# An attention and feed-forward block on eight cores: all five engines' written-out orders replaced, with the first low weight piece on GpSimd

## The chip, the cores and the metric

The kernel runs on one Trainium2 chip, on 8 cores at once. Every core holds 4 of the 32 batch entries and the same weights, and the cores don't talk to each other. The metric is the device time of the slowest core in microseconds. A profile shows one execution on that core: the busy time of the engines (PE is TensorE, DVE is VectorE, ACT is ScalarE, POOL is GpSimd, SP issues DMAs) and what each of them waited for.

## What is computed

Cut to what matters, for each batch entry of 256 tokens by 128 channels, with H = 8 heads of D = 64:

```
h = layernorm(x)
q, k, v = split((h @ Wqkv.T).reshape(T, 8, 3 * 64))
q, k = q + pe, k + pe                          # sinusoidal table
probs = softmax(causal(q @ k.T / 8))           # 256 x 256 for each head
x = x + layernorm((probs @ v) @ Wo.T)
y = layernorm(x)
x = x + layernorm(tanh(y @ weight @ aux_weight1 @ aux_weight2 + bias))
```

All inputs and outputs are float32.

## The kernel before

A core works on 4 batch entries b = 0 to 3, and on 4 pairs of heads for each: 16 units u = 4b + p. The chain of one unit goes through all engines:

- PE `make_qk(u)` (lines L949, L953, L958): queries and keys of two heads, as three products of a rounded high part and a low rest of x and of the weights. DVE `keep_qk(u)` adds the position table and moves them to SBUF.
- PE `make_scores(u)` (L975): matmuls with 64 rows of the array, both heads side by side. DVE `row_max(u)` (L684) adds the mask and finds the negative row maximum, ACT `exps(u)` (L326) the exponentials and their sums, DVE `invert_sums(u)` (L690) the reciprocals.
- `scale_probs(u)` multiplies by the reciprocals, on the engine that the table `SCALED_BY` names (POOL L524, DVE L697, ACT L335).
- PE `turn_probs(u)` (L986) transposes the probabilities in blocks of 64 by 64, `keep_turned(u)` (ACT L344, DVE L706) copies them to SBUF.
- PE `make_heads(u)` (L998) multiplies with the values, which `make_vals(b, t)` (L966 to L968) has made and `keep_vals` has copied. `keep_heads(u)` copies the result (ACT L349, DVE L711).

After the four units of an entry come `make_attn(b)` on PE (L923), `sum_squares(b)` on ACT (L359), `make_rstd("attn", b)` on POOL (L484), `make_x1(b)` on DVE (L724), `turn_y(b)` on PE (L1028), `keep_y(b)`, `make_ffn(b)` on PE, `add_bias(b)` on DVE (L745), `tanh(b)` on ACT (L373), and the last normalisation. The last entry, LAST = 3, goes in two tiles of 128 tokens. Ahead of all this stands the front of the pipeline: weights come in four pieces by DMA, `round_w(i)` on ACT (L299) makes the high part, `take_w_rest(i)` (POOL L473, DVE L572) the low rest. Piece 3, the value columns, is the last to be issued.

What sets the order: nothing is scheduled at run time. Each engine's block at the end of its function is a list of such calls, written out, and an engine runs its list strictly in order. Semaphores hold a call until its inputs exist, or until the PSUM bank that it writes has been read. The bank of each product is in a table (`QK_BANK`, `SCORES_BANK`, ...), the engine of each movable step in another (`SCALED_BY`, `HEADS_BY`, ...). PE's list holds explicit waits for the banks, such as `pe_eng.wait_ge(exps_done, 2)` ahead of `make_scores(2)`. The stretch of matmuls on `warm` at the start (L918) is filler.

Of the kernel before, what the change touches and what calls it, by code (L numbers as in the profile page):

```python
# [24 lines left out]
    "pool", "pool", "pool", "pool", "pool", "pool", "pool", "dve",  # L25
    "pool", "pool", "dve", "pool", "pool", "dve", "dve", "act",
# [3 lines left out]
    "act", "dve", "act", "act", "act", "act", "dve", "act",  # L30
)
HEADS_BY = (
    "dve", "act", "dve", "dve", "act", "dve", "act", "dve",
    "dve", "act", "dve", "dve", "act", "act", "dve", "dve",
# [12 lines left out]
SCORES_BANK = (4, 2, 2, 0, 2, 0, 2, 4, 2, 0, 2, 4, 0, 2, 0, 2)  # L47
TURNED_BANK = (0, 4, 4, 2, 0, 4, 0, 4, 4, 0, 4, 4, 2, 4, 2, 4)
HEADS_BANK = (6, 4, 5, 7, 6, 6, 5, 4, 7, 4, 5, 0, 6, 0, 3, 6)
VALS_BANK = (7, 4, 3, 7, 0, 7, 1, 6)  # L50
X_BANK = (1, 6, 6, 7)
FUSED_BANK = (2, 6)
ATTN_BANK = (7, 6, 7, 3, 4)
Y_BANK = (6, 0, 1, 0, 5)
FFN_BANK = (7, 0, 2, 3, 5)
# [23 lines left out]
def build_block(nc, x, w_qkv_t, w_o_t, w_ffn, bias, out, H):  # L79
# [6 lines left out]
    LAST = B - 1  # L86
# [14 lines left out]
    with ExitStack() as ctx:  # L101
# [54 lines left out]
        fused_kept = shared_sem("fused_kept", ("act", "dve"))  # L156
# [135 lines left out]
        def _(act):  # L292
# [101 lines left out]
            exps(2)  # L394
            exps(3)
            keep_vals(1, 0)
            keep_x_hi(2)
            keep_turned(0)
            keep_turned(1)
            exps(4)  # L400
            exps(5)
            keep_turned(2)
# [6 lines left out]
            keep_heads(1)  # L409
            exps(9)  # L410
            keep_turned(5)
            keep_turned(6)
            keep_heads(4)
            keep_turned(7)
            exps(10)
            exps(11)
            exps(12)
            keep_turned(8)
            sum_squares(0)
            exps(13)  # L420
            keep_fused(1)
            keep_heads(6)
            keep_y(0)
            keep_turned(10)
            exps(14)
            keep_turned(11)
            sum_squares(1)
            tanh(0)
            keep_vals(3, 0)
            exps(15)  # L430
            keep_heads(9)
            keep_turned(12)
            keep_turned(13)
            keep_vals(3, 1)
            keep_y(1)
            scale_probs(15)
            sum_squares(2)
            tanh(1)
            keep_turned(15)
            keep_heads(12)  # L440
# [803 lines left out]
```

## Time and profile before

| what | before |
|---|---|
| median of three timed runs | 76.73 us (76.58 to 76.94) |
| the profiled execution | 77.07 us, of which 75.3 us between the first and the last instruction of its slowest core, core 4 |
| the other cores' spans in it | 74.4 to 75.2 us (core 6: 74.4 us) |
| PE busy | 66.8 us (89%), 692 matmuls |
| DVE busy | 61.5 us (82%) |
| ACT busy | 55.9 us (74%) |
| POOL busy | 40.4 us (54%) |
| mean granted clock of PE, core 4 | 0.982 |

A busy share is a mean over stages with different limits. What counts is which engine's wait ended last in a stage. In a list of the chain, each line is a piece of time on the engine that the end of the program was then waiting for.

### The profile page before, as it was taken

What the parts mean: (1) busy time and instruction counts of PE and PEld (TensorE: products, weight loads), DVE (VectorE), ACT (ScalarE), POOL (GpSimd) and SP (SyncE); (2) the same over time, 40 slices, a digit from 0 to 9 for tenths busy, and PEclk for the clock granted to TensorE, in tenths of its full rate; (3) what the DMA queues carried; (4) which work ended last, traced back from release to release, by engine and by line L of the source; (5) the groups of instructions that cost most, each with busy time, mean ns of one, the idle gap of its engine ahead of it and who ended that gap; (6) DMA issues with size and microseconds to landing.
All of it is one profiled execution on the core that took longest, in us unless ns stands there. A gap on an engine that the chain in (4) does not pass through costs nothing.

```text
span 75.3 us, 2104 instructions; the slowest of 8 cores (74.4 to 75.3 us)
## 1 busy us (share of the span) xinstructions
PE 66.8 (89%) x692; PEld 55.7 (74%) x692; DVE 61.5 (82%) x273; ACT 55.9 (74%) x212; POOL 40.4 (54%) x64
## 2 busy tenths in 40 slices
PE   4958995999999999999999999999999999997200
PEld 3736884789888998767988997889867898794100
DVE  0074699989969999999989979989959639869980
ACT  3415329989899997999898999556997999236540
POOL 3142568699935959924049404729030843363860
PEclk9999999999999999999999999999999999999975
DMA  0768870000000000000000000000000002002004
GB/s 0 157 183 216 279 231 19 4 9 0 4 0 0 0 9 0 0 0 0 0 9 4 0 0 0 13 0 0 4 0 0 9 0 70 0 9 70 0 0 139
DMA packets 4027, 2.71 MB, mean 36 GB/s; under 512 B 432, under 2 KB 3760, under 8 KB 4016
## 3 DMA queue, kind: packets, MB, share of 16 engines
q1 hardware_dynamic: 3728, 2.49, 11.9%
q8 instruction: 6, 0.10, 0.5%
q10 hardware_dynamic: 288, 0.08, 0.5%
q14 instruction: 5, 0.04, 0.2%
HBM read 2.04 MB, written 0.52 MB: 34 GB/s over the span
## 4 chain that ended last, share of the span: by engine, by line
PE 71%; DMA 9%; DVE 6%; SPq 4%; POOL 2%; issue 2%; ACT 1%; DVEq 0%
PE banks L998 15%; PE banks L975 14%; PE banks L923 11%; PE banks L986 10%; DMA w_raw<-in_w_qkv_t 9%; PE banks L949 5%; PE banks L953 4%; PE banks L958 4%; PE banks L966 3%; PE banks L967 2%; PE banks L968 2%; SPq L269 2%; POOL w_lo L473 2%; DVE all_stats L608 2%; DVE ffn L745 1%
## 5 line engine op out<-in xcount | busy, mean ns | idle before, releaser
L326 ACT ACTIVATE probs<-banks,neg_max 128x256 f32<-128x256 f32 x64 | 26.2, 443 | 1.5 <-DVE neg_max L684 1.5
L684 DVE CUSTOM_DVE_ANT_0 banks<-banks,mask 128x256 f32<-128x256 f32 x64 | 20.8, 388 | 1.3 <-PE banks L975 1.1
L524 POOL TENSOR_TENSOR probs<-probs,inv_sum 128x512 f32<-128x512 f32 (+1 forms) x22 | 17.6, 829 | 4.5 <-DVE inv_sum L690 4.4
L326 ACT ACTIVATION_READ_ACCUMULATOR probs<-banks,neg_max 128x1 f32 x64 | 14.5, 227 | 0.0
L975 PE MATMUL banks<-qk 64*128 64x256 f32 (+1 forms) x128 | 13.2, 338 | 0.0
L344 ACT COPY pt<-banks 128x512 f32<-128x512 f32 (+1 forms) x28 | 11.9, 494 | 1.4 <-PE banks L986 1.4
L975 PEld LDWEIGHTS banks<-qk 64*128 64x128 f32 x128 | 10.7, 187 | 1.6 <-issue 0.2
L672 DVE TENSOR_TENSOR qk<-banks,pe 128x512 f32<-128x512 f32 x16 | 10.6, 679 | 1.5 <-PE banks L958 1.5
L998 PE MATMUL banks<-pt,vals 128*64 128x256 f32 (+1 forms) x128 | 11.4, 330 | 0.0
L998 PEld LDWEIGHTS banks<-pt,vals 128*64 128x64 f32 x128 | 8.0, 137 | 3.1 <-issue 0.4
L684 DVE DVE_READ_ACCUMULATOR2_ANT neg_max<- 128x1 f32 x64 | 9.0, 141 | 0.0
L986 PE MATMUL banks<-ident,probs 64*128 64x64 f32 x192 | 8.4, 227 | 0.0
L986 PEld LDWEIGHTS banks<-ident,probs 64*128 64x128 f32 x192 | 7.2, 138 | 1.2 <-issue 0.5
L923 PE MATMUL banks<-wo,heads_t 128*128 128x128 f32 x64 | 8.0, 276 | 0.0
L923 PEld LDWEIGHTS banks<-wo,heads_t 128*128 128x128 f32 x64 | 7.5, 192 | 0.2 <-issue 0.2
L484 POOL TENSOR_TENSOR attn_rstd<-attn_moments,half_power 128x2 f32<-128x2 f32 (+1 forms) x5 | 3.2, 636 | 8.1 <-ACT ffn_th L359 8.1
L949 PE MATMUL banks<-xt_hi,w_hi 128*128 128x256 f32 x32 | 7.1, 304 | 0.1
L953 PE MATMUL banks<-xt_lo,w_hi 128*128 128x256 f32 x32 | 6.5, 283 | 0.0
L958 PE MATMUL banks<-xt_hi,w_lo 128*128 128x256 f32 x32 | 6.3, 279 | 0.0
L949 PEld LDWEIGHTS banks<-xt_hi,w_hi 128*128 128x128 f32 x32 | 5.0, 188 | 1.2 <-ACT xt_hi L308 0.4
L484 POOL TENSOR_TENSOR y_rstd<-y_moments,half_power 128x2 f32<-128x2 f32 (+1 forms) x5 | 3.5, 712 | 4.3 <-DVE y_moments L615 4.3
L918 PE MATMUL banks<-warm 128*128 128x256 bf16 x24 | 4.7, 368 | 1.0 <-POOL warm L457 1.0
(84 smaller groups left out, 115.5 us busy)
## 6 DMA issues: line engine op xcount, KB each, us to landing
x_in<-in_x SPq DMA_DIRECT2D x4, 128.0 KB, 5.9
w_raw<-in_w_qkv_t SPq DMA_DIRECT2D x2, 256.0 KB, 5.9
out_x<-x SPq DMA_DIRECT2D x3, 128.0 KB, 1.9
w_raw<-in_w_qkv_t SPq DMA_DIRECT2D x2, 128.0 KB, 3.5
wo<-in_w_o_t SPq DMA_DIRECT2D x1, 256.0 KB, 6.8
w_ffn_sb<-in_w_ffn SPq DMA_DIRECT2D x1, 192.0 KB, 6.7
pe<-pe_table SPq DMA_DIRECT2D x1, 128.0 KB, 4.2
mask<-causal_mask SPq DMA_DIRECT2D x1, 64.0 KB, 4.9
```

The lines of the kernel that those rows point to most:

```text
L326: ins = nc.scalar.activation(some[:, h, lo:hi], scores_place(u, h)[:, lo:hi], ACT.Exp, bias=neg_max[:, u, i:i + 1], scale=-1.0, accum_out= ...
L344: ins = nc.scalar.copy(to, source)
L524: ins = nc.gpsimd.tensor_tensor(some, some, inv, ALU.mult)
L672: nc.vector.tensor_tensor(qk[u][:, :, :], qk_place(u).rearrange("p (a t) -> p a t", a=2), pe[:, :].unsqueeze(1).to_broadcast([P, 2, T]), A ...
L684: ins = nc.vector.tensor_tensor_reduce(some, some, mask[:, t * P:2 * P], -SCALE, HIGHEST, ALU.add, ALU.min, neg_max[:, u, i:i + 1])
L923: return mm(to, lhs, rhs, **flags)
L949: mm(to, w_hi[:, f], xt_hi[b][:, :], start=(a == 0), stop=False, skip_group_check=True)
L953: mm(to, w_hi[:, f], xt_lo[b][:, :], start=False, stop=False, skip_group_check=True)
L958: ins = mm(to, w_lo[:, f], xt_hi[b][:, :], start=False, stop=True, skip_group_check=True)
L975: ins = mm(scores_place(u, h)[:, at:at + keys], qk[u][r, 0, q_lo:q_lo + P], qk[u][r, 1, 0:keys], start=(at == 0), stop=True, skip_group_ch ...
L986: ins = nc.tensor.transpose(turned_place(u, f)[:, n * D:(n + 1) * D], some[r, h, lo:lo + P], ident[r, r])
L998: ins = mm(to[h * D:(h + 1) * D, :], vals[b][:, s, f:f + D], rhs[slot][:, h, :], start=(s == 0), stop=(s == 1))
```

## The change

The lists of all five engines are written in another order, and the tables of engines and banks have other entries. In `SCALED_BY`, 15 of 16 scalings are on POOL (11 before), one on DVE (4 before) and none on ACT (1 before). ACT copies 15 turned units (14 before) and 5 head results (6 before), DVE 12 (11 before). The low rest of weight piece 0 is made on POOL and that of piece 1 on DVE, which was the other way round. The copy of x's high part of entry 2, that of the second fused weight, that of entry 1's y and `center_first` go from ACT or POOL to DVE; `center_ffn(LAST, 0)` goes from DVE to ACT. `make_out(0)` and `make_out(1)` swap POOL and DVE. The normalisation of x stays where it was (`XN_BY`). The number of matmuls is unchanged, 692.

The core of the diff:

```diff
 SCALED_BY = (
-    "pool", "pool", "pool", "pool", "pool", "pool", "pool", "dve",
-    "pool", "pool", "dve", "pool", "pool", "dve", "dve", "act",
+    "pool", "pool", "pool", "pool", "pool", "pool", "pool", "pool",
+    "pool", "pool", "pool", "pool", "pool", "dve", "pool", "pool",
 )
...
-W_LO_BY = ("dve", "pool", "pool", "pool")
-X_HI_BY = ("act", "act", "act", "dve")
+W_LO_BY = ("pool", "dve", "pool", "pool")
+X_HI_BY = ("act", "act", "dve", "dve")
 XN_BY = ("none", "pool", "pool", "pool")
-FUSED_BY = ("dve", "act")
-Y_BY = ("act", "act", "act", "act", "act")
+FUSED_BY = ("dve", "dve")
+Y_BY = ("act", "dve", "act", "act", "act")
 FFN_NORM_BY = ("dve", "dve", "none")
-CENTERED_BY = ("none", "none", "act", "dve", "act")
-OUT_BY = ("pool", "dve", "dve")
-QK_BANK = (4, 3, 0, 1, 6, 5, 4, 7, 6, 7, 1, 6, 7, 6, 6, 2)
+CENTERED_BY = ("none", "none", "act", "act", "act")
+OUT_BY = ("dve", "pool", "dve")
+QK_BANK = (5, 3, 2, 7, 5, 6, 7, 6, 6, 5, 0, 7, 7, 1, 2, 5)
...
-X_BANK = (1, 6, 6, 7)
+X_BANK = (5, 7, 7, 6)
...
             make_ident()
             make_rstd("x", 0)
-            take_w_rest(1)
+            take_w_rest(0)
             take_w_rest(2)
...
             norm_x_first()
-            take_w_rest(0)
             keep_x_lo(0)
+            take_w_rest(1)
             keep_qk(0)
...
             row_max(0)
-            sum_first()
+            keep_qk(2)
             row_max(1)
-            keep_qk(2)
             keep_qk(3)
...
             keep_qk(11)
             row_max(7)
+            row_max(8)
+            keep_heads(0)
+            invert_sums(6)
+            keep_heads(1)
+            keep_heads(2)
...
             warm_up(3, 6)
+            pe_eng.wait_ge(x_lo_kept, 1)
             make_qk(0)
             warm_up(2, 6)
             make_qk(1)
...
             make_qk(3)
+            make_scores(2)
             make_vals(0, 0)
             pe_eng.wait_ge(exps_done, 1)
             make_vals(0, 1)
...
             make_heads(2)
+            pe_eng.wait_ge(heads_kept["dve"], 1)
+            turn_x(3)
+            pe_eng.wait_ge(heads_kept["dve"], 2)
             make_scores(9)
...
             make_heads(11)
...
+            make_ffn(0)
...
             turn_y(1)
+            make_vals(3, 0)
...
+            make_vals(3, 1)
+            pe_eng.wait_ge(exps_done, 16)
+            make_ffn(1)
+            pe_eng.wait_ge(ffn_finished, 1)
             make_attn(2)
-            make_ffn(1)
...
```

What moves, at three places. The first is PE's list where the first values are made; `qk2` are the queries and keys of unit 2, and L966 to L968 the three products of `make_vals(0, 0)`.

```order
 L949 MATMUL banks<-xt_hi0,w_hi 128x256 x2
 L953 MATMUL banks<-xt_lo0,w_hi 128x256 x2
 L958 MATMUL banks<-xt_hi0,w_lo 128x256 x2
+L975 MATMUL banks<-qk2 128x256 x2
+L975 MATMUL banks<-qk2 128x128 x2
 L966 MATMUL banks<-w_hi,xt_hi0 128x512
 L967 MATMUL banks<-w_lo,xt_hi0 128x512
 L968 MATMUL banks<-w_hi,xt_lo0 128x512
```

The scores of unit 2 stand between the last queries and keys of entry 0 and its first values; before, they stood behind both values and the turned x of entry 1.

The second is PE's list after the heads of entry 2 (`vals2`): `wf,yt1` is `make_ffn(1)`, `wo,heads_t2` is `make_attn(2)`, `x11` the turned y of entry 1, and the rows on `w_hi` and `w_lo` the values of entry 3.

```order
 L966 MATMUL banks<-w_hi,xt_hi3 128x512
 L967 MATMUL banks<-w_lo,xt_hi3 128x512
 L968 MATMUL banks<-w_hi,xt_lo3 128x512
-L1028 MATMUL banks<-ident,x11 128x128 x2
+L966 MATMUL banks<-w_hi,xt_hi3 128x512
+L967 MATMUL banks<-w_lo,xt_hi3 128x512
+L968 MATMUL banks<-w_hi,xt_lo3 128x512
+L923 MATMUL banks<-wf,yt1 128x128 x2
 L923 MATMUL banks<-wo,heads_t2 128x128 x8
-L923 MATMUL banks<-wf,yt1 128x128 x2
+L986 MATMUL banks<-ident,probs5 128x64 x12
 L986 MATMUL banks<-ident,probs6 128x64 x12
```

`make_ffn(1)` now stands ahead of `make_attn(2)`, behind both values of entry 3; before, it stood behind `make_attn(2)`.

The third is ACT's list at the same time of the program: `ffn_th1` is `tanh(1)`, `vals3` are the copies of entry 3's values, `ffn_th2` is `sum_squares(2)`, `pt01` and `pt11` the copy of a turned unit, and `probs7` a scaling.

```order
+L373 ACTIVATE ffn_th1<-ffn1 128x256
+L316 COPY vals3<-banks 128x512 x2
+L359 ACTIVATE ffn_th2,attn_moments<-banks,eps_root 128x128 x2
 L344 COPY pt01<-banks 128x512
 L344 COPY pt11<-banks 128x256
-L316 COPY vals3<-banks 128x512
-L366 COPY yt1<-banks 128x256
-L335 ACTIVATE probs7<-probs7,inv_sum 128x256 x2
-L335 ACTIVATE probs7<-probs7,inv_sum 128x128 x2
-L359 ACTIVATE ffn_th2,attn_moments<-banks,eps_root 128x128 x2
-L373 ACTIVATE ffn_th1<-ffn1 128x256
```

`tanh(1)` stands ahead of both copies of entry 3's values, of `sum_squares(2)` and of the copies of units 13 to 15. Before, it stood behind the copy of unit 13, the second copy of the values and `sum_squares(2)`, with the copy of unit 15 right behind it.

## Rows read from the trace of the kernel before

**Rows 1.** Waits of PE on core 4: waited for, us in total, times, longest.
```profile
PE banks L966 <- POOL w_lo L473: 0.8, 1, 0.8
```
**Rows 2.** Chain that ended last: start us, us, what.
```profile
11.55 1.29 POOL w_lo L473
...
14.83 1.51 PE banks L975 x16
16.33 0.43 PE banks L949 x2
16.76 0.23 PE banks L953 x2
...
21.15 1.53 PE banks L975 x16
...
24.28 0.52 PE banks L986 x12
24.80 0.71 PE banks L975 x8
...
29.74 0.37 PE banks L986 x12
...
38.47 0.42 PE banks L949 x2
...
50.01 1.36 PE banks L975 x16
...
66.63 0.47 ACT ffn_th L359 x2
```
**Rows 3.** Spans and granted clock, core 6.
```profile
core 6: 74.4 us, clock 0.985
```
**Rows 4.** Timeline of PE, core 4: start us, us, what.
```profile
12.97 0.47 PE L966 MATMUL banks<-w_hi,xt_hi 128*128 128x512 f32 x1 [0.84 <-POOL w_lo L473]
...
62.67 2.82 PE L998 MATMUL banks<-pt,vals 128*64 128x256 f32 x32
```
**Rows 5.** Timeline of PE, core 6.
```profile
12.00 0.47 PE L966 MATMUL banks<-w_hi,xt_hi 128*128 128x512 f32 x1 [0.29 <-POOL w_lo L473]
...
61.77 2.82 PE L998 MATMUL banks<-pt,vals 128*64 128x256 f32 x32
```
**Rows 6.** Timeline of PE at the first queries and keys, core 4.
```profile
6.67 0.50 PE L949 MATMUL banks<-xt_hi,w_hi 128*128 128x256 f32 x2
7.13 0.51 PE L953 MATMUL banks<-xt_lo,w_hi 128*128 128x256 f32 x2
```
**Rows 7.** Groups of POOL, from the page and by shape: busy us, mean ns.
```profile
L524 POOL TENSOR_TENSOR probs<-probs,inv_sum 128x512 f32<-128x512 f32 (+1 forms) x22 | 17.6, 829 | 4.5 <-DVE inv_sum L690 4.4
...
L473 POOL TENSOR_TENSOR w_lo<-w_raw,w_hi 128x256 fp32r<-128x256 f32 x1 | 0.7, 735 | 1.7 <-ACT w_hi L299 1.7
```
**Rows 8.** Timeline of DVE at three places, core 4.
```profile
33.07 0.41 DVE L711 COPY heads_t<-banks 128x256 f32<-128x256 f32 x1
...
55.92 0.61 DVE L724 SCALAR_TENSOR_TENSOR x<-banks,attn_rstd,x_in 128x128 f32<-128x128 f32 x2 [0.82 <-POOL attn_rstd L484]
...
61.96 0.61 DVE L745 SCALAR_TENSOR_TENSOR ffn<-banks,y_rstd,bias_rows 128x128 f32<-128x128 f32 x2 [0.95 <-PE banks L923]
```
**Rows 9.** Timeline of ACT, core 4.
```profile
15.13 1.08 ACT L316 COPY vals<-banks 128x512 f32<-128x512 f32 x2
...
58.23 1.63 ACT L344 COPY pt<-banks 128x512 f32<-128x512 f32 x4 [0.55 <-PE banks L986]
...
61.85 0.40 ACT L359 ACTIVATE ffn_th<-banks,eps_root 128x128 f32<-128x128 f32 x1
...
62.60 0.42 ACT L373 ACTIVATE ffn_th<-ffn 128x256 f32<-128x256 f32 x1
```
**Rows 10.** Timeline of ACT and POOL at the end, core 4.
```profile
71.25 1.15 ACT L379 ACTIVATE ffn_n<-ffn_th,ffn_moments 128x128 f32<-128x128 f32 x3
...
70.73 1.98 POOL L484 TENSOR_TENSOR ffn_rstd<-ffn_moments,half_power 128x2 f32<-128x2 f32 x3 [0.20 <-DVE ffn_moments L615]
```

More of the change, by code:

```diff
@@ L450, in _ @@
             center_ffn(2)
+            center_ffn(LAST, 0)
             center_ffn(LAST, 1)
@@ L534, in _ @@
             scale_probs(0)
+            scale_probs(1)
             make_rstd("x", 2)
             norm_x(2)
-            scale_probs(1)
             scale_probs(2)
@@ L829, in _ @@
             keep_x_hi(3)
-            row_max(8)
+            keep_x_lo(3)
+            row_max(9)
             invert_sums(7)
-            keep_x_lo(3)
-            keep_heads(0)
-            row_max(9)
-            mean_wo()
-            keep_heads(2)
-            scale_probs(7)
+            row_max(10)
+            invert_sums(8)
+            invert_sums(9)
             keep_heads(3)
-            invert_sums(8)
-            row_max(10)
-            invert_sums(9)
-            mean_first()
+            keep_fused(0)
@@ L843, in _ @@
             keep_qk(12)
+            keep_heads(4)
+            invert_sums(10)
+            row_max(11)
             keep_qk(13)
-            row_max(11)
-            invert_sums(10)
+            keep_fused(1)
+            keep_qk(14)
             row_max(12)
-            keep_fused(0)
-            scale_probs(10)
-            keep_qk(14)
+            invert_sums(11)
+            keep_turned(9)
+            invert_sums(12)
             row_max(13)
-            keep_heads(5)
-            invert_sums(11)
+            keep_qk(15)
@@ L868, in _ @@
-            make_x1(1)
-            keep_heads(8)
-            stats_y(1)
-            keep_heads(10)
+            invert_sums(14)
+            keep_heads(8)
+            make_x1(1)
+            keep_heads(9)
+            keep_heads(10)
+            stats_y(1)
+            add_bias(0)
+            invert_sums(15)
+            keep_y(1)
+            take_moments("y", 1)
             stats_ffn(0)
-            keep_heads(11)
-            take_moments("y", 1)
-            invert_sums(15)
-            scale_probs(14)
@@ L904, in _ @@
             stats_ffn(LAST, 1)
-            center_ffn(LAST, 0)
             take_moments("ffn", LAST, 1)
@@ L1166, in _ @@
-            turn_probs(11)
-            pe_eng.wait_ge(vals_kept["dve"], 2)
-            make_ffn(0)
-            make_attn(1)
-            pe_eng.wait_ge(exps_done, 15)
-            make_vals(3, 0)
-            pe_eng.wait_ge(ffn_finished, 1)
+            pe_eng.wait_ge(qk_kept, 16)
+            turn_probs(10)
+            pe_eng.wait_ge(exps_done, 14)
+            turn_probs(11)
+            pe_eng.wait_ge(heads_kept["act"], 2)
+            make_scores(14)
+            make_attn(1)
+            pe_eng.wait_ge(pt_kept["act"], 10)
```

272 lines of the change are left out of this document (130 added, 142 removed).

## The prediction, made before the changed kernel ran

> **What bounds the kernel now.** I read the chain that ended last first, in order of time. From 12.97 us it is PE alone, piece after piece, until ACT takes the tail over at 66.63 us [rows 2, 4]: 53.7 of 75.3 us. Then the waits of PE: ahead of that stretch it stood idle once, 0.8 us, for POOL's low rest of the last weight piece [rows 1], which POOL began at 11.55 us when the piece had landed and ACT had rounded it [rows 2]. Then the other cores of the same execution, to see whether PE really is the bound or other engines would have held it anyway. On core 6 the same piece landed earlier: its PE idled 0.29 us and began the first values at 12.00 us, 0.97 us ahead of core 4. Fifty microseconds on, at the last heads, it stands at 61.77 against 62.67 us, still 0.90 us ahead [rows 2, 4, 5], and its span is 74.4 us [rows 3]. So a microsecond at the front of PE's stretch comes out at the end almost whole, and nothing else in the stretch hides one. The reader is to see that busy shares of 82% for DVE or 74% for ACT don't matter until their new lists make PE wait.
>
> Within that stretch PE's time is not only its matmuls. It uses four shapes of the array: all 128 rows and columns (products with weights), 64 rows (scores), 64 by 64 (turning the probabilities), and 64 columns (heads). Three products behind scores start with a piece of 0.43 us where the next of the same size takes 0.23 us: a change into the wide shape costs 0.20 us. Turning behind wide products takes 0.52 us and behind scores 0.37 us: 0.15 us, and nothing. Scores behind turning take 0.71 us for one unit and 1.36 us for two, so 0.65 us for the second, and 0.06 us for the change; two units behind wide products take 1.51 us, so 0.15 us for that change [rows 2].
>
> **The change part by part.** The sum is made against the profiled execution, 77.07 us with its 1.77 us outside the span. It lies 0.34 us above the median, and I come back to that.
>
> The idle of PE: `make_scores(2)` now stands between the last queries and keys of entry 0 and the first values, and `keep_qk(2)` moves ahead of `row_max(1)` on DVE to feed it. The scores need 0.65 us plus two changes of shape, and 0.84 us (12.13 to 12.97 us) are idle [rows 4], so what PE does there was to be done later anyhow: -0.84 us on core 4, and -0.29 us where the piece lands as on core 6. The first values also no longer start from standstill, with 0.47 us instead of the 0.23 us of a running product [rows 2, 4]: -0.24 us. How it stays late: if the piece lands more than some 0.3 us after core 4's landing, PE waits again.
>
> The first queries and keys: bank 5 holds both the turned x of entry 0 (`X_BANK`) and the result of unit 0 (`QK_BANK`), so PE must wait for `keep_x_lo(0)` before it may write. Now it began at 6.67 us, and waited for the low part until 7.13 us for its second pair [rows 6]. In the new order the first pair, 0.23 us, starts at 7.13 us too: +0.23 us, and everything behind it is that much later. The low rest of piece 0 on POOL takes 0.73 us [rows 7] and starts at about 6.1 us as DVE's did, so it is done near 6.9 us, ahead of the third pair at 7.6 us; DVE makes piece 1 while PE works on unit 0. Both cost nothing; if POOL came 0.7 us later, unit 0 would wait for it.
>
> Changes of shape, counted from the two orders without the filler: 37 before, 45 after. Into the wide shape 11 become 12 (+0.20), wide to scores 4 become 5 (+0.15), wide to turning 6 become 5 (-0.15), turning to scores 6 become 9 (+0.18), scores to turning 4 become 6 (nothing). Two more go into heads from scores or wide products, which no row prices; the nearest are 0 and 0.20 us, and I take 0.05 us each, since heads behind other work show no long first piece. Sum +0.48 us; bounds 0.38 and 0.78 us.
>
> A rule speaks against such a cheap sum. The Trainium skill, "TensorEngine Tiling (Array Packing)", Key Properties, says that changing the tiling mode, not only the tile, drains TensorE. By it each of the eight additional changes would pay; the rows agree for 0.20 us into the wide shape and 0.15 us out of it, and not for the 0.37 us of turning behind scores [rows 2]. By the rule at its dearest row the sum would have +1.6 us here.
>
> Waits of before that go: PE's second queries and keys of entry 3 start with 0.42 us right behind the same kind of product, where 0.23 us is due [rows 2]: 0.19 us of waiting for a bank that ACT's copy of heads was to free. The new order leaves that bank to others. Scores of units 4 and 5 took 1.53 us behind turning, where 1.36 us is due: 0.17 us. Together -0.36 us; bounds 0 and -0.5 us, as more such may hide in pieces that I have no second of.
>
> Waits that come: `turn_x(3)` and `make_scores(9)` now wait for DVE's `keep_heads(0)` and `keep_heads(1)`. Before, DVE came to `keep_heads(0)` at 33.07 us [rows 8], having done the same maxima and copies but for some four tenths of a microsecond; less PE's lead I put it at 32.2 to 32.6 us, while PE is through `make_heads(2)` at about 32.3 us. A near tie: +0.2 us, as one missed tie cost 0.19 us. What is queued behind on PE is everything. The second is at the end, where `make_heads(13)` to `make_heads(15)` follow ACT's copies one by one: +0.1 us. Bounds 0 and 0.6 us (three ties missed).
>
> Off the path: POOL takes four scalings more. One costs 17.6 / 11 = 1.6 us [rows 7], so 6.4 us; POOL was busy 54% of the span. The three scalings that leave DVE, and the one that leaves ACT, free these engines, which pays only through the waits above. Those on POOL hold turning up only where the reciprocal comes late; I see `scale_probs(15)` nearest, done half a microsecond ahead of `turn_probs(15)`. The tail keeps its length: `center_ffn(LAST, 0)` leaves DVE, but ACT's three centring pieces filled 71.25 to 72.40 us and a fourth of 0.38 us ends at 72.8 us, and POOL's three powers end at 72.71 us [rows 10]; the last output step waits for both. Nothing, with 0.2 us either way.
>
> Sum on core 4: -0.84 - 0.24 + 0.23 + 0.48 - 0.36 + 0.30 = -0.43 us, so 76.6 us for that execution. With core 6's landing the first term is -0.29 us and the sum +0.12 us: 74.4 + 0.12 + 1.77 = 76.3 us. The median run lies between (its slowest core had a landing less late), and after the change its cores lie between 76.3 and 76.6 us. I take 76.4 us.
>
> **The rivals.** A, the forecast, 76.1 to 76.7 us.
>
> B: PE's near ties are missed more often, three more at 0.19 us each: 77.0 us. For it: an order whose engines are all more than half busy has many of them. Against it: before, only two such waits can be found in 54 us.
>
> C, slower: ACT's late list becomes the bound. `tanh(1)` now stands ahead of both copies of entry 3's values, `sum_squares(2)` and three copies of turned units. From its start to `make_heads(15)` ACT needs 0.42 + 1.08 + 2 x 0.40 + 1.5 x 1.63 = 4.75 us [rows 9]. Before, `make_heads(15)` started at 62.67 + 3 x 0.69 = 64.7 us (four heads from 62.67 us on in 2.82 us) [rows 4], so `tanh(1)` must begin by 60.0 us, or the end comes later than before; each tenth beyond costs a tenth. Before it began at 62.60 us, behind an `add_bias(1)` that had idled 0.95 us for PE [rows 8, 9], because `make_ffn(1)` stood behind `make_attn(2)`. Now it stands ahead of it, and from `make_x1(1)`, at 55.92 us before [rows 8], DVE has some 3.5 us of short calls to `add_bias(1)`: with a lead of half a microsecond 58.9 us, and `tanh(1)` at 59.5 us, 0.5 us in time. If only the idle of 0.95 us goes, it is 61.65 us and the end 1.7 us later, 78.4 us; halfway, 60.85 us and 77.6 us. The steps between are on five engines, and a late one is not caught up.
>
> D: both ties hold, and more of before's small waits go, 0.5 us in all: 75.9 us. For it: DVE loses three scalings and ACT one.
>
> E: every change of shape is dear, 8 x 0.20 = 1.6 us instead of 0.48 us: 77.5 us. Against it the 0.37 us of turning behind scores.
>
> **How the numbers follow.** A 0.46, D 0.23, B 0.11, C 0.16, E 0.04. 0.5% of 76.73 us is 0.38 us, about what can be told from no change here. Of A about half lies below 76.35 us: faster 0.24 + 0.23 = 0.47. Same 0.22 + 0.11 = 0.33. Slower 0.16 + 0.04 = 0.20. The range must reach D and B and leave out C's and E's prices: 75.6 to 77.2 us; for A alone 76.1 to 76.7 us.
>
> **What would show it.** No idle ahead of the first values, with the scores of unit 2 there, and PE unbroken to the last heads; the first pair of unit 0 behind `keep_x_lo(0)`; 45 changes of shape with the four prices above; `turn_x(3)` and `make_scores(9)` within 0.3 us of DVE's copies; `tanh(1)` before 60 us. Wrong, if PE shows idle over 0.5 us after 13 us, above all ahead of the last heads, or if cores with early and late weights no longer differ at the end by what they differ at the front.

## The result, and the profile after

| | before | after |
|---|---|---|
| median | 76.75 us (76.58 to 76.94, 4 runs) | 77.78 us (77.55 to 78.77, 4 runs) |
| ratio to before | | 1.0123, 95% interval 1.0086 to 1.016 |
| span of the slowest core, mean | 74.96 us (16 later runs) | 75.63 us (3 runs) |
| time outside that span, mean | 1.82 us (the same 16) | 2.07 us (3 runs) |

The changed kernel is slower by 1.2%, at 77.78 us, where 76.4 us and at most 77.2 us was forecast. Some 0.7 us of the loss lies inside the spans and 0.25 us outside. Executions in which the cores of a die, or a single core, took some 1 us or more longer than the others are left out of the ratios; where an experiment had few others, its remaining cores are read instead.

The page of the changed kernel, from its first lines (busy time by engine, then the clock in 40 slices), and the spans of three of its cores:

```profile
PE 68.3 (89%) x692; PEld 57.2 (74%) x692; DVE 60.4 (79%) x269; ACT 54.7 (71%) x207; POOL 45.7 (59%) x71
...
PEclk9998579999999999999999999999999999999996
```
```profile
core 2: 76.8 us, clock 0.968
...
core 4: 75.2 us, clock 0.982
...
core 6: 75.1 us, clock 0.986
```

DVE and ACT are less busy than before and POOL more, as the tables say, and the time is longer. The page shows core 2, whose clock fell to half in the fifth slice; that is a matter of its own, and all that follows is read from core 4. The waits of PE and its timeline at the first values, which answer to [rows 1, 4, 6] (columns of the first: waited for, us in total, times, longest; of the second: start, us, what, idle ahead):

```profile
PE banks L949 <- DVE xt_lo L661: 0.6, 1, 0.6
```
```profile
5.20 0.41 PE L938 MATMUL banks<-ident,xn 128*128 128x128 f32 x2 [0.43 <-DVE xn L645]
...
6.53 0.51 PE L949 MATMUL banks<-xt_hi,w_hi 128*128 128x256 f32 x2 [0.59 <-DVE xt_lo L661]
...
11.84 0.92 PE L975 MATMUL banks<-qk 64*128 64x256 f32 x8
12.70 0.50 PE L966 MATMUL banks<-w_hi,xt_hi 128*128 128x512 f32 x1
...
62.14 3.12 PE L998 MATMUL banks<-pt,vals 128*64 128x256 f32 x32
```

The wait for the last weight piece is gone, and the scores of unit 2 stand where it was. A wait for the low part of x stands ahead of the first queries and keys. The last four heads take 3.12 us, where [rows 4, 5] have 2.82 us. Two traces have no common zero: on core 4 the first turned x (L938) starts at 5.20 us here, and 0.60 us later in before:

```profile
5.80 0.41 PE L938 MATMUL banks<-ident,xn 128*128 128x128 f32 x2 [0.96 <-DVE xn L645]
```

So the table gives where PE stands in us behind its first turned x (start of the piece named, the first part of it where a piece has two; core 6 of before had its weights early, core 4 late):

| PE starts | before, core 6 | before, core 4 | after, core 4 |
|---|---|---|---|
| scores of unit 0 | 2.94 | 2.95 | 3.18 |
| first values | 6.62 | 7.17 | 7.50 |
| scores of unit 3 | 9.24 | 9.71 | 9.31 |
| last attention product | 59.18 | 59.66 | 59.99 |
| last feed-forward product | 63.77 | 64.25 | 64.70 |
| end of the span | 69.05 | 69.48 | 69.97 |

Up to the scores of unit 3 it went as forecast, within 0.1 us. From there to the last attention product before takes 49.94 or 49.95 us, whatever the weights did, and the changed kernel 50.68 us: 0.74 us more, where the forecast had 0.07 us. That is the main miss, and the first question for the experiments. (About 0.1 us of it is a matter of where the mark lies: the change of shape into scores stands ahead of the scores of unit 2 in before, and behind the mark in the changed kernel.)

### The profile page after: what moved, and what is told of

It reads as the page before. It is cut to its first block, busy times and chain, and to the rows that moved or that the text cites. A ratio compares the mean times of both kernels' runs of the same rounds, so it can differ in the third digit from the quotient of the medians.

```text
span 76.8 us, 2102 instructions; the slowest of 8 cores (75.1 to 76.8 us)
## 1 busy us (share of the span) xinstructions
PE 68.3 (89%) x692; PEld 57.2 (74%) x692; DVE 60.4 (79%) x269; ACT 54.7 (71%) x207; POOL 45.7 (59%) x71
## 4 chain that ended last, share of the span: by engine, by line
PE 76%; DVE 10%; DMA 4%; ACT 2%; issue 2%; POOL 2%; DVEq 1%
PE banks L998 15%; PE banks L975 14%; PE banks L923 11%; PE banks L986 9%; PE banks L949 6%; PE banks L953 5%; PE banks L958 5%; DMA x_in<-in_x 4%; PE banks L966 3%; PE banks L967 2%; PE banks L968 2%; DVE qk L672 2%; PE banks L938 2%; DVE all_stats L608 1%; DVE ffn L745 1%
## 5 line engine op out<-in xcount | busy, mean ns | idle before, releaser
L521 POOL TENSOR_TENSOR probs<-probs,inv_sum 128x512 f32<-128x512 f32 (+1 forms) x30 | 24.0, 826 | 7.5 <-DVE inv_sum L690 7.5
L344 ACT COPY pt<-banks 128x512 f32<-128x512 f32 (+1 forms) x30 | 12.7, 497 | 2.8 <-PE banks L986 2.6
L975 PE MATMUL banks<-qk 64*128 64x256 f32 (+1 forms) x128 | 14.1, 344 | 0.1
L998 PE MATMUL banks<-pt,vals 128*64 128x256 f32 (+1 forms) x128 | 12.0, 332 | 0.0
L949 PE MATMUL banks<-xt_hi,w_hi 128*128 128x256 f32 x32 | 7.8, 327 | 0.6 <-DVE xt_lo L661 0.6
L958 PE MATMUL banks<-xt_hi,w_lo 128*128 128x256 f32 x32 | 6.8, 296 | 0.0
L958 PEld LDWEIGHTS banks<-xt_hi,w_lo 128*128 128x128 f32 x32 | 5.4, 206 | 0.0
```

The lines of the kernel that those rows point to most:

```text
L344: ins = nc.scalar.copy(to, source)
L521: ins = nc.gpsimd.tensor_tensor(some, some, inv, ALU.mult)
L949: mm(to, w_hi[:, f], xt_hi[b][:, :], start=(a == 0), stop=False, skip_group_check=True)
L958: ins = mm(to, w_lo[:, f], xt_hi[b][:, :], start=False, stop=True, skip_group_check=True)
L975: ins = mm(scores_place(u, h)[:, at:at + keys], qk[u][r, 0, q_lo:q_lo + P], qk[u][r, 1, 0:keys], start=(at == 0), stop=True, skip_group_ch ...
L998: ins = mm(to[h * D:(h + 1) * D, :], vals[b][:, s, f:f + D], rhs[slot][:, h, :], start=(s == 0), stop=(s == 1))
```

## The experiments

The theory under test, N, is that PE is the bound and that its losses add up along its list: waits and changes of the array's shape. Its rival K is that the idle time at the start makes the clock fall; L says that the landing of the weights is what decides.

**1. What a change of shape costs.** The kernel before, with groups of matmuls appended to PE's list; the banks that they write are read by nobody.

```
+            for k, kind in enumerate("QSHQTFTQFQHFSFHSTHTSQTFQFHTQSTSHFTHQHSFSQ"):
+                for n in range(3):
+                    price_of(kind, 3 * k + n)
```

> The kernel before, with 126 groups of products appended to PE's list behind the last feed-forward product, without waits between them: queries and keys (Q), scores (S), turning (T), heads (H), and fp32 products of the full array as in the attention output (F), three groups of a kind at a time, so that each of the 20 changes from one kind to another occurs twice. Their results go to banks that nobody reads. The price of a change X to Y is the time from the start of the last X to the start of the second Y, less one steady group of X and one of Y. Theory N as priced in the prediction: into Q or F 0.20 us, Q to S and Q to T 0.15, T to S 0.06, S to T 0.00, into H 0.05, and then the changes of shape explain +0.48 us of the miss and the rest must be waits. Rival N2 (the shapes were under-priced; read from the places where the two traces part): Q to S 0.27, T or Q to H 0.15 to 0.20, H to F 0.20, the others as N; the eight additional changes then cost 0.8 us or more. Rival E (every change drains the array for the same time): all 20 within 0.05 us of each other, at about 0.20 us. Time some 70 us above before, which says nothing by itself.

The timeline of PE on core 0, some of the blocks of three groups (L1215 is Q, L1218 F, L1223 S, L1229 T, L1233 H; the shape of the array stands behind MATMUL):

```profile
103.48 2.23 PE L1223 MATMUL banks<-qk 64*128 64x256 f32 x24
105.54 1.28 PE L1229 MATMUL banks<-ident,probs 64*128 64x64 f32 x36
106.76 2.17 PE L1233 MATMUL banks<-pt,vals 128*64 128x256 f32 x24
108.86 1.33 PE L1229 MATMUL banks<-ident,probs 64*128 64x64 f32 x36
110.03 2.18 PE L1223 MATMUL banks<-qk 64*128 64x256 f32 x24
112.14 2.37 PE L1215 MATMUL banks<-xt_hi,w_hi 128*128 128x256 f32 x18
114.44 1.33 PE L1229 MATMUL banks<-ident,probs 64*128 64x64 f32 x36
115.70 2.95 PE L1218 MATMUL banks<-wo,heads_t 128*128 128x128 f32 x24
...
131.10 1.28 PE L1229 MATMUL banks<-ident,probs 64*128 64x64 f32 x36
132.22 2.19 PE L1223 MATMUL banks<-qk 64*128 64x256 f32 x24
```

Each block lasts from its start to the next one's. A turning group takes 0.373 us, measured inside a block, so three take 1.12 us: the block between two blocks of scores lasts 1.12 us (131.10 to 132.22 us), the one between scores and heads 1.22 us (105.54 to 106.76 us), the one between wide products 1.26 us (114.44 to 115.70 us). The first and the last group of a block thus carry a part each of the changes on its two sides. From the starts of the single groups come the prices, in us, both occurrences of each within 0.01 us:

```
from \ to    Q      F      S      T      H
Q            -    -0.01   0.19   0.14   0.15
F           0.01    -     0.20   0.14   0.14
S           0.20   0.20    -    -0.01   0.15
T           0.20   0.20   0.05    -     0.15
H           0.21   0.20   0.20   0.15    -
```

Neither N nor E as written: the changes into heads cost 0.15 us and not 0.05 us, the others that N priced are within 0.05 us of its prices, and the 20 are far from equal. The rows also show what sets them apart: scores and turning run in the same shape, `64*128`, and moving between them costs 0.00 and 0.05 us, whereas every move between `128*128`, `64*128` and `128*64` costs 0.14 to 0.21 us. The Trainium skill, "TensorEngine Tiling (Array Packing)", Key Properties, says that changing the tiling mode, and not merely the tile, drains TensorE. The measured table agrees, with 0.14 to 0.21 us for each such change and 0.05 us or less without one. With these prices the changes of shape of the two lists, 37 and 45, come to 4.98 and 5.66 us: +0.68 us, of which the two additional ones into heads are 0.30 us. Of the eight more, five are between turning and scores and cost 0.13 us together.

**2. The wait ahead of the first queries and keys.** Taken out of the changed kernel by another bank for the turned x of entry 0, and put into the kernel before by itself.

```
-X_BANK = (5, 7, 7, 6)
+X_BANK = (1, 7, 7, 6)
-            pe_eng.wait_ge(x_lo_kept, 1)
             make_qk(0)
```

> The changed kernel with the turned x of entry 0 in bank 1 instead of bank 5, so that PE need not wait for the low part before the first queries and keys. Theory N (the loss is a sum of new PE waits and changes of shape): the idle of 0.59 us ahead of the first queries and keys goes, the first scores start 2.94 us after the first turned x instead of 3.18, and all behind it is 0.24 us earlier: 77.5 us against 77.8 for the changed kernel. Rival K (that idle lets PE's clock fall on a core now and then, and the slowest core sets the time): no core shows a granted clock below 1.0 between 6 and 10 us any more, and the time comes within 0.3 us of the kernel before, 76.8 to 77.0 us.

> The kernel before with one line of the change alone: PE waits for the low part of entry 0 ahead of the first queries and keys, which nothing there needs. Theory N: 0.24 us more at the front, of which cores with a late weight piece lose nothing, as they idle later anyway: 76.8 to 77.0 us. Rival K: in some executions one core is over 1 us longer, with its clock at half speed between 6 and 10 us, and the median is 77.3 us or more.

In bank1 the scores of unit 0 start at 2.93 us behind the first turned x and the last attention product at 59.71 to 59.72 us (cores 1, 2 and 5; 59.92 to 60.02 us on six cores of the changed kernel): -0.26 us, kept that far. In before_wait it is 3.17 us and 59.41 to 59.43 us (cores 0 and 7): +0.24 us. So the wait costs what was forecast, 0.23 us, and it is passed on whole. The idle time ahead of the first values does not swallow it: on core 0 of before_wait it is 0.30 us, as on core 6 of before, because POOL comes to the last low weight rest 0.23 us later too (5.41 against 5.18 us), without idle time of its own. So on such cores the 0.3 us are POOL's order and not the landing; whether a core with a late piece would lose nothing, as expected, no core of before_wait shows. Of bank1 one execution counts, 77.79 us where 77.5 us was expected; a single time does not measure 0.26 us, so the gain is read from PE alone.

Rival K has its own trace. On core 2 of before_wait the scores of unit 0 started at 4.45 us, as they did at 4.52 us on core 2 of the changed kernel. The windows of that core of the changed kernel (stretch, its sum, PE busy, granted clock, DMA share, GB/s):

```profile
6.00:8.00 2.00, 1.40 (x9) 0.77 0.89 243
8.00:10.00 2.00, 2.00 (x11) 0.50 1.05 312
10.00:12.00 2.00, 2.00 (x18) 0.87 0.46 129
```

From 8 to 10 us PE ran at 1.2 GHz, right behind the 0.6 us of waiting, and it cost 1.3 us. The wait alone does not do it, as the other cores had it too. The first turned x of three cores, core 2 of the changed kernel, core 5 of bank1 and core 1 of wlo_swap:

```profile
5.59 0.41 PE L938 MATMUL banks<-ident,xn 128*128 128x128 f32 x2 [1.05 <-DVE xn L645]
```
```profile
6.03 0.41 PE L938 MATMUL banks<-ident,xn 128*128 128x128 f32 x2 [1.05 <-DVE xn L645]
```
```profile
5.96 0.41 PE L938 MATMUL banks<-ident,xn 128*128 128x128 f32 x2 [1.42 <-DVE xn L645]
```

The last two, idle as long but without the wait behind it, kept the full clock, and so did all cores with the wait and at most 0.85 us idle here. The three cores whose clock fell (core 2 of the changed kernel and of before_wait, core 3 of after_tail in experiment 7) had both, 1.04 to 1.10 us and the wait. So K's mechanism shows, on three cores whose x came late. Core 6 of before_wait (0.92 us idle, and a shorter wait) came to these scores at 4.50 us too, its products as slow, but its trace has the full clock; what slowed it stays open. It is no part of the 1.2%, whose executions have no such core. How often it strikes stays open: in a later series of before, 4 of 13 executions had one core at 76.2 to 76.6 us, but only one of these cores had a low mean clock (0.953; the others 0.987 to 0.990), so most have another cause.

**3. The low weight pieces exchanged alone** (the calls in the two lists move with the table).

```
-W_LO_BY = ("dve", "pool", "pool", "pool")
+W_LO_BY = ("pool", "dve", "pool", "pool")
```

> The kernel before with only the exchange of the first two low weight pieces between POOL and DVE (POOL makes piece 0, DVE piece 1 behind the low part of x of entry 0). Theory N: POOL's 0.73 us, begun near 6.1 us, is done ahead of the third pair of unit 0, and DVE's 0.42 us is done before unit 1 needs it: the scores of unit 0 within 0.1 us of before (2.94 us behind the first turned x). Rival P (POOL's longer piece holds unit 0): +0.3 us or more there, and the same at the end.

The scores of unit 0 start at 2.93 to 2.94 us behind the first turned x, the last attention product at 59.17 to 59.22 us (cores 1, 4 and 6). Nothing is lost, as forecast.

**4. The idle ahead of the first values.** Twice, on the kernel before: filled by the scores of unit 2 as in the change, and avoided by loading the last weight piece earlier. Both cuts show one list. In filler DVE's `keep_qk(2)` also moves ahead of `row_max(1)`, and the banks are renamed; in w3_early `take_w_rest(3)` also moves ahead of POOL's powers for x of entry 1, and `row_max(0)` ahead of DVE's steps on that x.

```
             make_qk(3)
+            make_scores(2)
             make_vals(0, 0)
...
             turn_x(1)
             pe_eng.wait_ge(exps_done, 2)
-            make_scores(2)
             make_scores(3)
```

> The kernel before with one part of the change alone: the scores of unit 2 ahead of the first values, the queries and keys of unit 2 kept ahead of the maxima of unit 1, and the banks renamed so that nothing else has to wait (the turned x of entry 1 has a bank of its own). If the prediction's first term is right as a mechanism, no core's PE waits for the low rest of the last weight piece any more, cores with early and late weights come to the third scores within 0.2 us of each other, late cores gain 0.4 to 0.8 us and early ones -0.2 to +0.1 us (two more changes of shape, 0.4 us, against 0.29 us of idle and 0.24 us of a start from standstill); the time is that of the slowest core, so -0.2 to -0.6 us: 76.2 to 76.5 us. Rival L (the landing was never what the median paid, as the slowest core of a typical execution is only 0.3 us behind its median): within 0.15 us of before, 76.6 to 76.9 us. Rival W (the wait moves to the exponentials of unit 1, which now come 0.7 us later and hold the third scores): +0.2 us or more on every core.

```
             load_w(2)
             sp.dma_start(mask[:, P:2 * P], mask_dram).then_inc(mask_in, 16)
-            load_x(1)
             load_w(3)
+            load_x(1)
```

> The kernel before with the last weight piece issued ahead of x of entry 1, and with the steps on that x behind the first row maximum on DVE and behind the last low weight rest on POOL. Theory N, by which PE alone bounds the kernel before from its first values on: the idle of 0.3 to 1.0 us ahead of the first values goes, the cores come closer to each other, and the time is 75.9 to 76.3 us. If instead other engines would hold PE anyway: within 0.2 us of before, with the wait moved to the turned x of entry 1 or to the scores behind it.

filler: 77.03 us, ratio 1.0039 (1.0018 to 1.0059), slower. The timeline of PE, core 4:

```profile
11.92 0.92 PE L975 MATMUL banks<-qk 64*128 64x256 f32 x8 [0.15 <-DVE qk L672]
12.77 0.50 PE L966 MATMUL banks<-w_hi,xt_hi 128*128 128x512 f32 x1
...
14.58 0.92 PE L975 MATMUL banks<-qk 64*128 64x256 f32 x8
```

All cores begin the scores of unit 3 at 9.14 to 9.15 or 9.37 to 9.40 us behind the first turned x, and none waits for weights. But the scores that fill the idle time wait for DVE themselves, 0.15 us, and by the length of its groups PE then waits for DVE twice more: 0.14 us for the low part of x ahead of the next queries and keys, 0.17 us for the queries and keys kept ahead of the turned x of entry 2. At the last attention product core 4 stands at 59.55 us, against 59.18 and 59.66 us on cores of before with early and late weights. The slowest core's span is 75.20 us in the mean (74.96 us in before), the middle one's 74.91 us (74.57 us). On cores with early weights this is rival W in its size; its mechanism, the third scores held by the exponentials of unit 1, does not show. In w3_early (one execution counts, 76.99 us) the timeline of PE on core 6 reads:

```profile
12.51 0.40 PE L968 MATMUL banks<-w_hi,xt_lo 128*128 128x512 f32 x1
13.45 0.44 PE L938 MATMUL banks<-ident,xn 128*128 128x128 f32 x2 [0.54 <-POOL xn L493]
13.84 0.92 PE L975 MATMUL banks<-qk 64*128 64x256 f32 x8
```

The values start at 6.17 us, and the idle time has moved behind them, to POOL's normalised x of entry 1, which now comes later. The last attention product stands at 59.44 us, 0.26 us worse than with early weights in before. So what PE saves there comes back as another wait. The moves on POOL and DVE put the steps on that x later by themselves; whether early weights would pay without them stays open.

**5. The last heads.** The copy of turned unit 14 moved from ACT to DVE in the changed kernel (the call moves between the lists too), then together with the bank of experiment 2.

```
-    "act", "dve", "act", "act", "act", "act", "act", "act",
+    "act", "dve", "act", "act", "act", "act", "dve", "act",
```

> The changed kernel with the copy of turned unit 14 on DVE, where it was before, instead of ACT. Theory N: the heads of units 13 to 15 go back from 0.76 us each to 0.65 us, as ACT has two copies there instead of three: 0.3 us less, 77.5 us. Rival K: no change beyond 0.1 us, 77.8 us.

> The changed kernel with two of its own waits taken out together: the turned x of entry 0 in bank 1, so that the first queries and keys need not wait for its low part, and the copy of turned unit 14 on DVE instead of ACT. Theory N (the losses are a sum along PE): -0.26 us and -0.24 us add up at the first part of the last attention product, from 59.99 us to 59.45 to 59.55 us behind the first turned x, against 59.18 us on early cores of before; 77.2 to 77.3 us, between the two kernels. Rival M (both wait for the same later thing, so the second gains nothing): 59.7 us, 77.5 us. What is left against before, 0.3 us, is then the shape changes alone.

ACT's timeline of the changed kernel shows what it relieves (core 4):

```profile
59.88 0.42 ACT L373 ACTIVATE ffn_th<-ffn 128x256 f32<-128x256 f32 x1 [1.30 <-DVE ffn L745]
60.20 1.06 ACT L316 COPY vals<-banks 128x512 f32<-128x512 f32 x2
...
61.84 2.40 ACT L344 COPY pt<-banks 128x512 f32<-128x512 f32 x6
64.06 0.85 ACT L349 COPY heads_t<-banks 128x256 f32<-128x256 f32 x2
```

Three copies in a row, 0.8 us each, feed heads that take 0.65 us. With one copy on DVE the heads of units 13 and 14 take 0.67 and 0.65 us instead of 0.76 us each, and the last attention product starts at 59.75 us: -0.24 us. Together with the bank it is 59.49 to 59.52 us on cores 0, 4 and 7, which start without delay, and the time 77.45 us, ratio 1.0079 (1.0055 to 1.0103). The two gains add up along PE, as N says. The median gains 0.33 us, less than their sum and than expected: the slowest span is 0.41 us shorter (75.22 us in the mean), but the time outside it is 2.26 us. The 0.33 us that PE is still behind an early core of before are not the changes of shape alone, as expected either; these are 0.68 us, and waits of before that are gone stand against them.

**6. A wait of before that the change removes, removed alone.** The heads of unit 4 kept by DVE instead of ACT in the kernel before (cut to one of the waits that change with it).

```
-            pe_eng.wait_ge(heads_kept["act"], 2)
+            pe_eng.wait_ge(heads_kept["dve"], 4)
             make_qk(13)
```

> The kernel before with one copy moved: the heads of unit 4 kept by DVE instead of ACT, so that the second queries and keys of entry 3 need not wait for a bank behind ACT's copies of turned units. This is the one wait of before that the prediction named and sized by itself, 0.19 us, among those that go. Theory N: from the queries and keys of unit 12 to the scores of unit 11 1.79 us in before on every core, 1.60 us here, and the first part of the last attention product as much earlier (59.00 instead of 59.18 us behind the first turned x on cores with early weights): 76.5 us, faster than both kernels by a little. Rival M (the wait is part of a chain that DVE or ACT hold anyway, and comes back at the next scores): the gain is gone by the scores of unit 13, time within 0.05 us of before.

The timeline of PE at the second queries and keys of entry 3, core 6, in before and then in heads4:

```profile
37.17 0.40 PE L958 MATMUL banks<-xt_hi,w_lo 128*128 128x256 f32 x2
37.48 0.50 PE L949 MATMUL banks<-xt_hi,w_hi 128*128 128x256 f32 x2
...
38.38 1.58 PE L975 MATMUL banks<-qk 64*128 64x256 f32 x16
```
```profile
36.87 0.40 PE L958 MATMUL banks<-xt_hi,w_lo 128*128 128x256 f32 x2
37.10 0.40 PE L949 MATMUL banks<-xt_hi,w_hi 128*128 128x256 f32 x2
...
37.89 1.58 PE L975 MATMUL banks<-qk 64*128 64x256 f32 x16
```

The second product follows 0.23 us behind the last of the first, where it took 0.31 us, and the scores follow 0.79 us behind it, where it took 0.90 us: 0.19 us, of which 0.14 us is left at the last attention product (59.03 to 59.06 us). The ratio is 0.9973 (0.9950 to 0.9996): this version is faster than both kernels, by 0.3% and, by the two ratios to before, 1.5%.

**7. The time outside the spans.** First the moves at the end, alone in before, and undone in the changed kernel.

```
-CENTERED_BY = ("none", "none", "act", "dve", "act")
-OUT_BY = ("pool", "dve", "dve")
+CENTERED_BY = ("none", "none", "act", "act", "act")
+OUT_BY = ("dve", "pool", "dve")
```

> The kernel before with only the end of the change: the last tile but one of entry 3 centred by ACT instead of DVE, and the output sums of entries 0 and 1 exchanged between POOL and DVE. The changed kernel's time lies 1.97 to 2.18 us above the span of its slowest core, before's 1.75 to 1.92 us, which the prediction's sum took as a constant 1.77 us. Theory O (these moves at the end, by the order of the last stores, add the 0.2 us outside the span): 1.95 us or more above the span here, time 76.9 us. Rival S (the 0.2 us has to do with something else): 1.75 to 1.92 us, time 76.5 to 76.9 us. The prediction's step on the tail (nothing, with 0.2 us either way) is tested as well: from PE's last feed-forward product to the end of the span 5.28 us in before, and within 0.1 us of that here.

> The changed kernel with the end as before: the last tile but one of entry 3 centred by DVE, the output sums of entries 0 and 1 by POOL and DVE. Theory O: outside the span 1.75 to 1.92 us, time 77.4 to 77.5 us. Rival S: outside still 1.97 to 2.2 us, time 77.6 to 77.8 us. Spans as those of the changed kernel (slowest core 75.5 to 75.8 us) by both.

tail_only has 1.76 to 1.92 us outside, so the moves at the end alone do not add it (S). after_tail has 1.92, 1.93, 1.98 and 2.62 us, which is too wide to say more. tail_only is slower for a reason of its own, ratio 1.0092 (1.0067 to 1.0118). The timeline of POOL, core 6:

```profile
65.41 0.77 POOL L485 TENSOR_TENSOR y_rstd<-y_moments,half_power 128x2 f32<-128x2 f32 x1 [0.93 <-DVE y_moments L616]
66.23 0.73 POOL L518 TENSOR_TENSOR x<-ffn_n,x 128x256 f32<-128x256 f32 x1
66.91 1.08 POOL L485 TENSOR_TENSOR attn_rstd<-attn_moments,half_power 128x1 f32<-128x1 f32 x2
```

I had put the output sum of entry 1 one call too late, ahead of the powers for the last entry's attention, which had been waiting for nothing else: 0.6 us at the last feed-forward product, which starts at 64.39 us instead of 63.77 us. The changed kernel has it one call earlier, in POOL's idle time. So tail_only says nothing of the changed kernel's tail; that reads from the table above (5.27 us from the last feed-forward product to the end, 5.28 us and 5.23 us in before).

Then the length of the engines' programs, since the pages show 5 packets of instruction fetch on one queue in every variant of the changed kernel, and 6 in every variant of before.

```
+            for i in range(5):
+                nc.vector.memset(pad_dve[:, i:i + 1], 0.0)
             stats_x_first()
```

> The changed kernel with five one-column memsets ahead of DVE's first statistics, in time that DVE spends waiting for x. The time outside the span is 1.97 to 2.18 us in the changed kernel and 1.75 to 1.92 us in before, and the pages differ in one more place: the queue of instruction fetches with 16 KB packets (q8) has 5 packets in the changed kernel and all its variants and 6 in before and all its variants. Theory F (the programs of the engines have other lengths, so the last fetch falls inside the span or behind it, and behind it, it is paid): with DVE's program as long as before's again, 6 packets and 1.75 to 1.92 us outside; time 77.4 us. Rival G (DVE's length has nothing to do with it): 5 packets, 1.97 us or more. The padding itself costs nothing on PE's path by both: scores of unit 0 3.17 us behind the first turned x.

> The changed kernel with four two-column activations ahead of ACT's first work, in time that ACT spends waiting. Theory F for ACT's program (161 instructions against 165 in before): 6 packets on q8 and 1.75 to 1.92 us outside the span; rival G: 5 packets, 1.97 us or more. Spans as the changed kernel's by both.

> The kernel before with seven one-column memsets on POOL behind the identity, in time that POOL spends waiting, so that its program is as long as the changed kernel's (82 instructions against 75). Theory F for POOL's program: 5 packets on q8 and 1.97 us or more outside the span, time 76.9 us; rival G: 6 packets, 1.75 to 1.92 us, time 76.7 us.

The cut is pad_dve's; the other two put their small instructions on ACT and, in before, on POOL. Outside are 2.19 to 2.46 us, 2.08 to 2.32 us and 1.76 to 1.93 us, and the packets stay 5, 5 and 6. The length of any one of these three programs does not decide it. What makes these 0.25 us stays open.

## Why the prediction was wrong, step by step

- **The idle of PE ahead of the first values, and the start from standstill: right.** With the wait at the start and the scores' two changes of shape, the sum had -0.50 us for core 4 and +0.05 us for core 6 at the scores of unit 3; measured are -0.40 and +0.07 us. Counted from group to group, what is gone on core 4 is 1.08 us, as the two terms have it. The fill has a cost that the sum left out: the scores of unit 2 wait 0.15 us for DVE's `keep_qk(2)`. That the whole idle time was a gain is another matter: filler shows that the same filling in before gains the late cores 0.1 us at the end and costs the early ones 0.4 us.
- **The first queries and keys, +0.23 us: right**, 0.24 to 0.26 us by experiment 2. The pieces exchanged cost nothing, as said.
- **Changes of shape, +0.48 us: too small by 0.20 us.** The count, 37 to 45, was right. The term that was mis-sized is "heads 0.05 us each": 0.15 us each by experiment 1, whatever stands ahead. "Heads behind other work show no long first piece" looked at the first piece alone; two thirds of the price lie in the last piece of the work ahead. The four shapes of the prediction are three in the rows: turning runs in `64*128`, as scores do. That is why turning behind scores cost nothing, which was taken as evidence against the rule. Rival E's 77.5 us was nearer in time by luck: it priced the eight changes at 1.6 us, but five of them change no mode, and all eight cost 0.68 us.
- **Waits of before that go, -0.36 us: right in kind, rather too small.** By the same accounting (each group's length, less its steady length and the price of its changes, from the scores of unit 3 to the last attention product) the two that were named come to 0.35 us, and some 0.55 us are gone in all; one is confirmed alone by heads4.
- **Waits that come, +0.30 us: too small by over half a microsecond, the largest miss.** By that accounting 0.85 to 0.9 us came. The tie that was named first, the turned x of entry 3 and the scores of unit 9, was kept. Those that were not seen are many and small: 0.14 us ahead of the scores of unit 4, 0.12 us ahead of the feed-forward product of entry 0, 0.05 us at each of six turnings or scores, where the same pieces in the same surroundings show none elsewhere; and the heads of units 13 and 14 lost 0.22 us, where the prediction had 0.1 us for 13 to 15 (experiment 5: 0.24 us). This is rival B's mechanism, missed near ties, and about its size, 0.57 us more; what PE waited for at the six small ones is not shown. The chain of the changed kernel on core 4 (start, us, what) shows the second of these:

```profile
52.95 0.86 ACT pt L344 x2
...
54.88 0.70 POOL attn_rstd L481
...
55.70 0.62 DVE x L724 x2
...
56.36 0.71 PE banks L923 x4
```

  In before the chain was PE alone from 12.97 to 66.63 us [rows 2]; here it leaves PE for three engines, and comes back 0.12 us late. From the scores of unit 3 on, new waits less old ones are +0.31 us and the changes of shape +0.42 us (with the 0.10 us that lies behind the mark); together they are the 0.74 us.
- **Rival C, ACT's late list: not held off, it came in part.** Read off the trace, `tanh(1)` began at 59.88 us, with 59.5 us forecast and 60.0 us as the limit. But these two were worked out on core 4 of before, whose first turned x came 0.60 us later. Behind the first turned x it began at 54.68 us, with 53.7 us forecast and 54.2 us as the limit. The steps behind it took 4.36 us to the end of the last copy (59.88 to 64.24 us) instead of 4.75 us, which made up for most of that. The heads of units 13 and 14, each behind its own copy, still lost 0.22 us, already counted above; taking one copy out of the list gave them back (experiment 5).
- **The tail, nothing: +0.10 us**, between the turned y of entry 2 and the last feed-forward product (3.72 against 3.62 us). Its cause is not shown.
- **The time outside the span, taken as a constant 1.77 us: +0.25 us**, unexplained (experiment 7).
- **From core to median.** On core 4 the sum was -0.43 us and +0.49 us is measured, on core 6 +0.12 and +0.92 us. Of the 0.92 us between sum and measurement on core 4, the steps above give about 0.85 us: 0.37 us from waits that come less those that go, 0.20 us from changes of shape, 0.15 us for the scores of unit 2, 0.12 us behind the last attention product, 0.01 us at the start. The forecast then let all cores of the changed kernel lie between 76.3 and 76.6 us. But the slowest stays 0.35 us above the middle one (75.63 and 75.28 us; before 74.96 and 74.57 us), since the landing was not the only thing that sets cores apart: in every kernel some start their first queries and keys 0.25 us later than others. On these the first turned x takes 0.66 us instead of 0.41 us. In wlo_swap it is nearly all that sets core 0 (59.44 us at the last attention product) apart from core 4 (59.17 us), both with 0.3 us of idle time ahead of the first values.

## What to carry to other kernels

Price a change of the array's shape by start-to-start times on both sides of it, once, with a block of each kind appended to the kernel, and count only the changes that change the shape that the profile prints. Where one engine is busy without a gap, the risk of a new order is in its many new near ties, a few hundredths of a microsecond each, and not in the one or two that a reader can find; a new order wants a larger allowance for waits that come than for waits that go. An idle gap that differs from core to core is worth no more than its share in the slowest core, and what fills it must not itself have to wait for a busy engine. And a limit worked out on one trace holds on another only from a common event on: read off the page `tanh(1)` was in time, measured from the first turned x it was late.

## What the runs showed of the hardware that I had not expected

Two pairs of calls of DVE of the same kind and size, one beside a scaling on POOL and one beside one of its powers (core 4 of the changed kernel, DVE and then POOL):

```profile
59.94 1.62 DVE L756 TENSOR_SCALAR ffn_n<-ffn_th,ffn_moments,ffn_rstd 128x128 f32<-128x128 f32 x2
...
63.14 0.60 DVE L756 TENSOR_SCALAR ffn_n<-ffn_th,ffn_moments,ffn_rstd 128x128 f32<-128x128 f32 x2 [0.58 <-POOL ffn_rstd L481]
```
```profile
59.87 1.61 POOL L521 TENSOR_TENSOR probs<-probs,inv_sum 128x512 f32<-128x512 f32 x2
...
63.07 0.71 POOL L481 TENSOR_TENSOR attn_rstd<-attn_moments,half_power 128x2 f32<-128x2 f32 x1
```

1.62 against 0.60 us. Each of DVE's first two calls ends 0.08 us behind one of POOL's two (60.99 and 60.91 us, 61.56 and 61.48 us), and POOL's first had begun 0.07 us ahead. The Trainium skill, "SBUF — State Buffer", Who interferes with whom, says that such a call of DVE can, where its operands allow it, enter a mode that takes two pairs of ports, one of them shared with GpSimd, and that whichever of the two issues later is then blocked for the whole instruction. The trace agrees for the scaling. It does not for the power: POOL's began 0.07 us ahead of DVE's second pair and ran until 63.78 us, and that pair still took 0.60 us. On PE's path it shows no cost here; POOL's next power idled 0.86 us for the moments that DVE made behind the first pair. It is one place in one trace, but a possible price of moving scalings to POOL.
